# Halved loads in the first two blocks of a split-precision heat kernel

## The diff under test

All loads of blocks 0 and 1 (loads 0 to 11) come as two transfers of 512 KB, each with a semaphore of its own, so that what reads the first half waits for that half alone. Loads 12 to 62 stay whole. The wait that keeps loads 8 and 9 off the slots of x is made ahead of the first half alone. Chunks and all computation stay as they are.

```diff
@@ -57,7 +57,7 @@
 PIECE_TABLE = []
 for _load in range(LOADS):
-    _size = LOAD // 2 if _load == 0 else LOAD // 4 if _load == LOADS - 1 else LOAD
+    _size = LOAD // 2 if _load < FIRST_LOAD[2] else LOAD // 4 if _load == LOADS - 1 else LOAD
     PIECE_TABLE += [(_load, _start, _size) for _start in range(0, LOAD, _size)]
@@ -182,7 +182,7 @@
         raw_loaded = [sem(f"raw_loaded{k}") for k in range(RAW)]
-        first_loaded = [sem(f"first_loaded{k}") for k in range(2)]
+        first_loaded = [sem(f"first_loaded{k}") for k in range(2 * FIRST_LOAD[2])]
@@ -240,11 +240,11 @@
         def loaded(load, start):
 
-            if load == 0:
-                return first_loaded[start * 2 // LOAD], 16
+            if load < FIRST_LOAD[2]:
+                return first_loaded[load * 2 + start * 2 // LOAD], 16
             if load == LOADS - 1:
                 return last_loaded[start * 4 // LOAD], 16
-            before = [k for k in range(1, load) if k % RAW == load % RAW]
+            before = [k for k in range(FIRST_LOAD[2], load) if k % RAW == load % RAW]
             return raw_loaded[load % RAW], 16 * (len(before) + 1)
@@ -264,7 +264,7 @@
-                if RAW - X_SLOTS <= load < RAW:
+                if RAW - X_SLOTS <= load < RAW and start == 0:
 
                     sp.wait_ge(x_lo_ready, (load - (RAW - X_SLOTS) + 1) * XG // X_SLOTS)
```

## The program it belongs to

```python
def reference(x, adj, evals, t):          # x: 4096 x 128, adj: 4096 x 4096, float32
    t_eff = jnp.clip(t[0], 1e-08, None)
    x_spec = jnp.einsum('nk,nc->kc', adj, x)
    coefs = jnp.exp(-evals * t_eff)[:, None]
    out = jnp.einsum('nk,kc->nc', adj, coefs * x_spec)
    return _layernorm(x + out, axis=-1)
```

## Where the time went without the edit

| | before |
|---|---|
| median of 3 runs | 251.23 us (251.22 to 251.98) |
| profiled execution, its own time | 250.92 us |
| its span (slowest core, core 3) | 249.3 us |
| spans of the eight cores | 244.5 to 249.3 us |
| PE busy | 230.2 us (92%) |
| DVE busy | 190.4 us (76%) |
| ACT busy | 165.4 us (66%) |
| adj loads, issue to landing (median, 1 MB) | 20.3 us |

### One profiled run, no edit

One profiled execution on the slowest core, in us unless ns is written; L12 is line 12 of the kernel. 1 busy time (PEld: TensorE's weight loads), 2 busy tenths in 40 slices (PEclk: granted clock), 3 DMA queues, 4 the chain that ended last, 5 costly groups with the idle time before them and its releaser, 6 DMA issues.

```text
span 249.3 us, 3907 instructions; the slowest of 8 cores (244.5 to 249.3 us)
## 1 busy us (share of the span) xinstructions
PE 230.2 (92%) x1152; PEld 193.2 (77%) x1152; DVE 190.4 (76%) x204; ACT 165.4 (66%) x200; POOL 1.9 (1%) x8
## 2 busy tenths in 40 slices
PE   4296899999999999999999999999999999999961
PEld 2274898888888888888888888888888888889940
DVE  1255994999898898888998789977998699875313
ACT  3164965977866886776777587857786678754122
POOL 3000000000000000000000000000000000000000
PEclk9679589999999999999999999999999999999998
DMA  5999999999999999999999999969999799300001
GB/s 91 247 379 326 347 336 346 347 335 326 343 357 340 351 329 333 344 321 344 343 350 330 330 338 336 355 262 347 322 333 338 231 294 338 152 0 3 0 0 43
DMA packets 10595, 69.73 MB, mean 280 GB/s; under 512 B 1216, under 2 KB 1488, under 8 KB 2512
## 3 DMA queue, kind: packets, MB, share of 16 engines
q1 hardware_dynamic: 10368, 69.34, 82.4%
q10 hardware_dynamic: 144, 0.13, 0.2%
q0 software_dynamic: 64, 0.02, 0.1%
HBM read 69.22 MB, written 0.26 MB: 279 GB/s over the span
## 4 chain that ended last, share of the span: by engine, by line
PE 86%; DMA 7%; SPq 2%; ACT 1%; issue 1%; DVE 1%; ACTq 0%; DVEq 0%
PE y_ps L460 23%; PE y_ps L459 23%; PE y_ps L463 23%; DMA raw<-adj 7%; PE turn_ps L484 6%; PE o_ps L501 3%; PE o_ps L505 3%; PE o_ps L502 3%; PE yt_ps L494 1%; SPq L276 1%; SPq L266 1%; PE o_ps L471 1%; PE yt_ps L516 1%; ACT a_hi L308 0%; ACT y_sb L362 0%
## 5 line engine op out<-in xcount | busy, mean ns | idle before, releaser
L381 DVE TENSOR_TENSOR a_lo<-raw,a_hi 128x1024 fp32r<-128x1024 f32 (+1 forms) x131 | 154.4, 1198 | 36.9 <-ACT a_hi L308 34.3
L308 ACT ACTIVATE a_hi<-raw 128x1024 fp32r<-128x1024 f32 (+1 forms) x131 | 133.4, 1036 | 54.2 <-PE y_ps L463 31.0
L459 PE MATMUL y_ps<-a_hi,x_hi 128*128 128x512 f32 (+1 forms) x288 | 107.2, 378 | 6.1 <-ACT a_hi L308 6.0
L460 PE MATMUL y_ps<-a_hi,x_lo 128*128 128x512 f32 (+1 forms) x288 | 105.0, 371 | 0.0
L463 PE MATMUL y_ps<-a_lo,x_hi 128*128 128x512 f32 (+1 forms) x288 | 80.9, 370 | 0.0
L459 PEld LDWEIGHTS y_ps<-a_hi,x_hi 128*128 128x128 f32 x288 | 55.7, 193 | 16.5 <-issue 7.9
L460 PEld LDWEIGHTS y_ps<-a_hi,x_lo 128*128 128x128 f32 x288 | 55.7, 193 | 8.7
L463 PEld LDWEIGHTS y_ps<-a_lo,x_hi 128*128 128x128 f32 x288 | 51.9, 192 | 9.4 <-issue 0.2
L386 DVE TENSOR_TENSOR at_lo<-turn_ps,at_hi 128x512 fp32r<-128x512 f32 x32 | 21.9, 684 | 0.0
L484 PE MATMUL turn_ps<-ident,raw 128*128 128x128 f32 x128 | 19.6, 277 | 0.0
L315 ACT ACTIVATE at_hi<-turn_ps 128x512 fp32r<-128x512 f32 x32 | 18.6, 582 | 1.2 <-PE turn_ps L484 1.2
(11 more groups left out here) (39 smaller groups left out, 51.6 us busy)
## 6 DMA issues: line engine op xcount, KB each, us to landing
raw<-adj SPq DMA_DIRECT2D x62, 1024.0 KB, 20.3
raw<-adj SPq DMA_DIRECT2D x2, 512.0 KB, 9.9
raw<-x SPq DMA_DIRECT2D x1, 1024.0 KB, 14.4
raw<-adj SPq DMA_DIRECT2D x4, 256.0 KB, 18.0
raw<-x SPq DMA_DIRECT2D x1, 768.0 KB, 10.8
raw<-x SPq DMA_DIRECT2D x1, 256.0 KB, 2.9
out<-y_sb SPq DMA_DIRECT2D x1, 128.0 KB, 1.8
out<-y_sb ACTq DMA_DIRECT2D x1, 128.0 KB, 2.2
```

Source lines behind the costliest of these rows:

```text
L308: act.activation(split_chunk(a_hi, c), raw_chunk(c), ACT.Copy).then_inc(a_hi_ready, 1)
L381: dve.tensor_tensor(split_chunk(a_lo, c), raw_chunk(c), split_chunk(a_hi, c).bitcast(F32), ALU.subtract).then_inc(a_lo_ready, 1)
L459: pe.matmul(y, x_hi[:, n], hi[:, columns], start=c == FIRST_CHUNK[b] and i == 0, stop=False)
L460: pe.matmul(y, x_lo[:, n], hi[:, columns], start=False, stop=False)
```

## A guess before measuring

TensorE was taken to bound the kernel, never pausing mid-kernel from 36 us, so only its waits for data at the start could shrink: 251.2 - 1.3 = 249.9 us, range 248.2 to 251.5 us.

## Timing with the edit

Change in run time: +3.0%.

| | before | after |
|---|---|---|
| median | 251.22 us | 258.77 us (257.57 to 259.62, 4 runs) |
| ratio | | 1.030, 95% interval 1.024 to 1.035: slower |
| profiled execution, its own time | 250.92 us | 257.57 us |
| span of its slowest core | 249.3 us (core 3) | 256.0 us (core 6) |
| spans of the eight cores | 244.5 to 249.3 us | 247.3 to 256.0 us |

Some executions fall in a slower state; the medians here leave them out, and of the later run with rows 12 KB apart, whose trace was taken in one, only cores 0 to 3 are read, which were not slowed.

What follows compares the result with a forecast made beforehand.

Steps and rivals of the forecast that it cites:

- a gain of 1.3 us from an earlier start: Kernel start: `ident_r` and the first product after TensorE's wait, up to 26.07 us, move 1.3 to 1.4 us earlier.
- First failed step: Load 2: a megabyte takes about 3.3 us, so its first half should land about 1.6 us sooner.
- The sum: Whole kernel: 251.2 - 1.3 = 249.9 us.
- A small slip: Load 2: ScalarE does chunk 6 at 23.2 us instead of 24.69 us; the shift was taken as 1.3 to 1.4 us.
- Second failed step: After the start: later loads land ahead of need and ScalarE works without a gap, so the shift should last.
- The pause before the first product with `ident_r`: Start: load 1's first chunk comes 0.98 us sooner, TensorE also stops sooner, and its pause stays near 3.2 us.
- the fall to half clock: Start: with TensorE's pause staying near 3.2 us, its fall to half clock was expected to stay.
- The further issues of SyncE: Load queue: eleven further issues cost nothing, since the queue runs far ahead.
- The rival that was named: Start: moved pauses lengthen the slowest core's half-clock stretch by 4 us, losing 2 us, giving 251.9 us; chance of slower 0.12.

## Review

### Why the prediction was wrong

**What was said and what came.** The forecast was a gain of 1.3 us from an earlier start; measured was a loss of 7.5 us (251.22 to 258.77 us). The main cause: each half transfer reads rows of 4 KB that start 8 KB apart, and with that pitch the loads land later, so that TensorE runs out of data. On the slowest core the mean rate from 12 to 54 us fell from 347 to 307 GB/s, in dips to about 180, and the last halved load (load 11) landed at 58.1 us on the latest core instead of 51.4. With the halves laid out contiguously, and the transfers, packets, issues and semaphores of the change kept, the kernel took 251.5 us (ratio 1.0015, 95% interval 0.999 to 1.004). With the halves in a tensor of their own it took 250.3 us with rows 12 KB apart, 252.6 with 16 KB, and with 8 KB, without the other half in the gaps, 257.5 us.

The lateness has two parts. In the mean of the eight cores load 11 landed at 55.4 us instead of 50.0. The rate from 12 to 54 us fell from 345 to 322 GB/s. And by that landing a core had moved 16.36 MB instead of 15.61, since more data of later loads came ahead of its last parts. At 322 GB/s the extra 0.75 MB are some 2.3 us of the 5.3 us, and the lower rate costs about as much over the 13 MB moved from 12 us on (estimates).

**First failed step: that a half megabyte takes half the time of a megabyte, and that the stream of loads is as fast as before.** The sum had no term for slower loads. The forecast took 3.3 us for a whole megabyte from the trace before and halved it. That figure belongs to rows of 8 KB that fill memory without gaps. The diff changes this without naming it: `[:, start:start + size]` of a row-major block is a strided read. The first half of load 2, forecast 1.6 us ahead of the whole load's old landing, came 0.4 us ahead in the mean of the eight cores (21.7 against 22.1 us), and load 11 landed 6 us later on the slowest core (57.4 against 51.4 us). A small slip stands beside it: the rows of the trace give 1.5 us for the second chunk of load 2 (24.69 to 23.2 us), where the forecast went on with 1.3 to 1.4.

**Second failed step: that later loads land ahead of need.** With contiguous halves no time was won, though the first half of load 2 landed 1.0 us earlier in the mean (21.1 us). TensorE's full busy stretch from 36 us on was read as a margin of the loads. It was less of one than that. ScalarE, which works four chunks ahead of TensorE, was already at the loads' heels in the kernel before. Its waits between 50 and 245 us, before the change (total, times, longest; all but one of the 15 lie before 109 us):

```profile
ACT a_hi L308 <- DMA raw<-adj: 13.5, 15, 1.2
```

and its timeline there, core 3, where loads 11 and 12 land at 51.4 and 54.3 us:

```profile
51.59 2.01 ACT L308 ACTIVATE a_hi<-raw 128x1024 fp32r<-128x1024 f32 x2 [0.91 <-DMA raw<-adj]
54.45 2.01 ACT L308 ACTIVATE a_hi<-raw 128x1024 fp32r<-128x1024 f32 x2 [0.86 <-DMA raw<-adj]
```

It begins 0.14 us after both landings. TensorE lives on the few chunks of lead. With contiguous halves five of the eight cores paused 1.1 to 3.3 us between 30 and 80 us, where no core paused before (0.05 us at most): a core that began load 2 at 19.45 us waited 3.25 us for `y_sb` at 64.7 us. An early start does not bring this alone. Before the change one core began load 2 at 19.91 us and never paused, but its load 11 was there at 47.6 us, where that of the other core came at 50.0. By these two cores, the start moves while the later loads do not, and the lead shrinks by the difference. For the same reason late loads became time once the lead was used up: kernels in which load 11 landed at 51.4 to 54.2 us on the latest core (of the cores read) took 250.3 to 252.6 us, and those with 57.0 to 58.7 us took 257.4 to 258.8 us.

The pauses are not all of the missing gain. The slowest core with contiguous halves did not pause; its load 2 came only 0.5 us ahead of that of the slowest core before. And the forecast gain was not out of reach: with rows 12 KB apart the kernel took 250.3 us against 251.4 of the kernel before measured beside it, 1.0 us less (95% interval 0.4 to 1.7 us), although three of the four cores read in its trace paused for 1.2 to 2.4 us. Why this layout gains and the contiguous one does not, no run shows.

**How the lateness reached TensorE.** Not through the products' own data. The long pause of the changed kernel (3.74 us up to 72.84 us) ended with the copy `y_sb`, which takes 0.58 us but stood on ScalarE behind the rounding of a chunk four chunks ahead, whose load landed at 70.91 us. Right behind it TensorE ran its products at 0.63 to 0.78 us instead of 0.40, at a granted clock of 0.50 from 72.8 to 76.0 us, which cost further time. The pauses make 4.4 us of the 6.7 us between the slowest cores, and the longer busy time of TensorE 2.1 us.

**What held.** The pause before the first product with `ident_r` stayed (forecast 3.2 us, measured 3.54), as did the fall to half clock after it (0.50 from 24.9 to 31.6 us). The further issues of SyncE cost nothing that shows: the run with contiguous halves has them all.

**The rival that was named was the wrong one.** The forecast's way to a slower kernel was a longer stretch at half clock at the start. On the core that set the end, the stretch at half clock at the start was no longer than before (clock 0.50 from 24.9 to 31.6 us, and from 25.9 to 32.5 us on the slowest core before). What was added is the short one at 72.8 us, and that followed a pause.

**What stays open.** Why 8 KB, and not 12 or 16, is slow. That all rows of one transfer start on the same of two sets of addresses was disproved in that form by the run with rows 16 KB apart, which should have been slower still. The core's 16 DMA engines are busy at once (9 tenths or more of each early slice of the page), and the dips come and go at different times on different cores. So a pattern of several rows, engines or cores that meet in one part of the memory is possible. It is not shown: no run tried a single core or another order of rows. Nor is it shown why more data of later loads comes ahead with 8 KB than with 16 KB. The Trainium skill (DMA: Bandwidth & Descriptors, Latency and other measured facts) reports copies that get slower as the row pitch grows in powers of two, from 207 GB/s at 512 KiB to 103 at 4 MiB, that are restored by a padding of 4 KiB or avoided by contiguous tiles, and marks its mechanism as an inference. The runs here agree in that 8 KB is slow and 12 KB and contiguous rows are fast, at a far smaller pitch. They do not agree in the growth: 16 KB lost only 0.5%, less than 8 KB.

### What to carry to other kernels

When a transfer is cut in two, lay the pieces out contiguously in memory, or look at the pitch of the rows that each piece now reads: the same bytes in packets of the same size took the kernel from 251.5 to 258.8 us by pitch alone. Before counting a gain at the start, look at the engine that touches the data first, behind the start too: if it begins a tenth of a microsecond after the landings, the loads have little margin however full the last engine's row is, and an earlier start can be handed back, in part or in full (none of it was kept with contiguous halves, 1.0 of 1.3 us with rows 12 KB apart). Look also at when a load lands and not only at the mean rate: rows 8 KB and 16 KB apart had nearly the same (324 and 327 GB/s in the mean of the cores), and load 11 landed 3 us apart. And read the GB/s beside the DMA's busy share, since the page's share stayed at 9 tenths in each of the early slices in which the rate fell.

### What the runs showed of the hardware

- Rows of 4 KB at a pitch of 8 KB lose about 12% of the rate on the slowest core (347 to 307 GB/s) and 7% in the mean of the eight (345 to 322), in dips of several microseconds to some 180 GB/s; at 4 KB and 12 KB the kernel loses nothing that matters (251.5 and 250.3 us), at 16 KB little time (252.6 us), though 5% of the mean rate (327 GB/s).
- Loads on one queue are not filled strictly in turn. Loads 0 to 11 and x are 14.7 MB, but when load 11 had landed, a core had moved 15.6 MB before the change and 16.4 MB after it (mean of the eight cores, packet records): most of the excess is data of later loads.
- Packets of 4 KB as such are nearly as good as packets of 8 KB: 338 against 347 GB/s with contiguous halves. The HBM Reference of the Trainium skill (Specifications) puts a core's share at about 358 GB/s when both cores of a pair read; the long means here, 338 to 347 GB/s, lie a little under that.
- Transfers of 64 partitions by 8 KB ran at 212 GB/s in the mean, and the kernel took 272.9 us.
